# Cross attention: low value parts as zero-padded stationary blocks of 128 columns

## The diff under test

The low values get blocks of 128 columns in which the head's 32 columns hold the values and the other 96 are zero. The matmul with them then has the full width and writes all 128 partitions of the bank. GpSimd zeroes the blocks at the start of the program.

```diff
-    vT_lo = sb("vT_lo", [P, UNITS, LTS, HU, DQ], F16)
+    vT_lo = sb("vT_lo", [P, UNITS, LTS, HU, P], F16)
...
                 nc.tensor.matmul(bank[:], vT_hi[:, u, lt, h, :], lo, start=False, stop=False)
-                nc.tensor.matmul(bank[h * DQ:(h + 1) * DQ, :], vT_lo[:, u, lt, h, :], hi, start=False,
-                                 stop=False).then_inc(s_wd, 1)
+                nc.tensor.matmul(bank[:], vT_lo[:, u, lt, h, :], hi, start=False, stop=False).then_inc(s_wd, 1)
...
                     for v in (vT, vT_hi):
                         nc.gpsimd.memset(v[:, :, :, h, q * DQ:(q + 1) * DQ], 1.0 if q == (h + HU // 2) % HU else 0.0)
+                    nc.gpsimd.memset(vT_lo[:, :, :, h, q * DQ:(q + 1) * DQ], 0.0)
...
-                ins = nc.vector.tensor_tensor(vT_lo[:, u, :, h, :], tiles[:, 0:LTS, h, :],
+                ins = nc.vector.tensor_tensor(vT_lo[:, u, :, h, h * DQ:(h + 1) * DQ], tiles[:, 0:LTS, h, :],
                                               vT_hi[:, u, :, h, h * DQ:(h + 1) * DQ], ALU.subtract)
```

## The program it belongs to

```python
qk = jnp.einsum('bhdq,bhdl->bhql', qh, kh) * scale      # 8 heads of 32 rows
sm = jax.nn.softmax(qk, axis=-1)
ret = jnp.einsum('bhql,bhdl->bhdq', sm, vh)             # changed here: this product
```

## Baseline

| what | value |
|---|---|
| time, median of 2 runs | 484.24 us (483.49 to 484.99) |
| the profiled execution: its time / span of its slowest core | 484.23 us / 482.4 us |
| TensorE / VectorE / ScalarE / GpSimd busy | 85% / 72% / 60% / 46% of the span |
| TensorE's share of the chain that ended last | 57% (VectorE 25%) |
| low-value matmuls, line 1287 | 32, the first at 300.2 us, the last at 402.0 us |
| median of one, as the profile models it | 390 ns |
| memsets of the value blocks, line 1407 | 24 at 0.31 us, 0.25 us apart, from 2.2 to 8.3 us |
| the last GpSimd work before 26 us ends | 16.5 us |

### One profiled run, no edit

How to read it: one execution, slowest core, us unless ns; L and a number is a source line. 1 busy time by engine, 2 the same in 40 slices (tenths; PEclk the granted TensorE clock), 3 DMA queues, 4 the chain that set the end, 5 groups by cost and what they waited for, 6 DMA issues and landing times.

```text
span 482.4 us, 7290 instructions; the slowest of 8 cores (479.5 to 482.4 us)
## 1 busy us (share of the span) xinstructions
PE 412.0 (85%) x2384; PEld 222.6 (46%) x2384; DVE 347.1 (72%) x744; ACT 291.1 (60%) x634; POOL 220.8 (46%) x259
## 2 busy tenths in 40 slices
PE   0588996999999999999966685899997999999871
PEld 0234552655555455555644231234343556767440
DVE  0757577787878966757664678688899387878973
ACT  1656958569496764748362114476866687667561
POOL 9333335333343442424340204435575676757762
PEclk9999998999999999999985896999999999999997
DMA  7644232331405212005001000161000000000001
GB/s 188 195 143 117 74 94 80 128 121 45 144 11 167 73 58 76 1 6 115 2 13 51 4 0 5 50 147 45 1 0 1 1 0 2 1 1 3 22 23 43
DMA packets 15665, 27.18 MB, mean 56 GB/s; under 512 B 2824, under 2 KB 7304, under 8 KB 15500
## 3 DMA queue, kind: packets, MB, share of 16 engines
q1 hardware_dynamic: 15628, 26.72, 19.3%
HBM read 22.50 MB, written 1.05 MB: 49 GB/s over the span
## 4 chain that ended last, share of the span: by engine, by line
PE 57%; DVE 25%; ACT 6%; issue 5%; POOL 3%; DMA 3%; SPq 0%; POOLq 0%; ACTq 0%; DVEq 0%
PE bank L333 19%; PE bank L413 6%; PE bank L378 5%; PE bank L1664 5%; PE bank L1291 4%; DVE r_w L697 3%; PE bank L1675 3%; DVE c_mx L1468 3%; PE bank L1250 3%; PE bank L1268 2%; PE bank L364 2%; DVE r_w L1039 2%; PE bank L398 2%; DMA r_out<-in_ls_hws 2%; DVE r_w L1048 1%
## 5 line engine op out<-in xcount | busy, mean ns | idle before, releaser
L333 PE MATMUL bank<-r_w,r_x_parts 128*128 128x512 f16 x576 | 136.5, 388 | 5.5 <-DVE r_w L697 5.1
L333 PEld LDWEIGHTS bank<-r_w,r_x_parts 128*128 128x128 f16 x576 | 55.0, 99 | 69.8 <-DVE r_w L697 8.3
L1438 POOL TENSOR_TENSOR r_v<-r_scores,r_v 128x512 f16<-128x512 f32 x32 | 39.7, 1244 | 42.0 <-ACT r_scores L1362 31.7
L1468 DVE TENSOR_REDUCE c_mx<-bank 128x1 f32<-128x512 f32 x64 | 42.0, 684 | 19.7 <-PE bank L1250 19.3
L1664 PE MATMUL bank<-r_ctx,r_w 128*128 128x256 f16 x352 | 45.6, 272 | 3.7 <-DVE r_wo L1835 3.0
L413 PE MATMUL bank<-r_wo,r_out_t 128*128 128x512 f16 x192 | 45.6, 387 | 0.8 <-DVE r_out_t L716 0.8
L697 DVE SCALAR_TENSOR_TENSOR r_w<-r_stage,r_w 128x256 f16<-128x256 f32 x64 | 35.2, 603 | 15.2 <-ACT r_w L489 15.1
L1362 ACT ACTIVATE r_scores<-bank 128x512 f32<-128x512 f32 x64 | 37.5, 594 | 11.1 <-PE bank L1268 10.8
L633 POOL TENSOR_TENSOR a_rno<-a_ssq,a_neg_half 128x8 f32<-128x8 f32 x16 | 26.3, 1645 | 36.2 <-DVE a_ssq L725 35.9
L1664 PEld LDWEIGHTS bank<-r_ctx,r_w 128*128 128x128 f16 x352 | 33.1, 98 | 20.3 <-issue 7.7
L652 POOL TENSOR_TENSOR a_ari<-a_ass,a_neg_half 128x4 f32<-128x4 f32 x16 | 18.5, 1153 | 48.9 <-DVE a_ass L755 48.9
(11 more groups left out here) (170 smaller groups left out, 840.9 us busy)
## 6 DMA issues: line engine op xcount, KB each, us to landing
r_stage<-in_w_qg SPq DMA_DIRECT2D x16, 384.0 KB, 3.6
r_stage<-in_w_kv SPq DMA_DIRECT2D x16, 384.0 KB, 4.1
r_stage<-in_w_o SPq DMA_DIRECT2D x16, 256.0 KB, 2.7
r_stacks<-r_ctx SPq DMA_DIRECT2D x48, 32.0 KB, 1.9
r_stage<-in_gate_up_packed SPq DMA_DIRECT2D x2, 704.0 KB, 7.8
r_wo<-in_down_scales SPq DMA_DIRECT2D x1, 1408.0 KB, 11.8
xs<-in_x SPq DMA_DIRECT2D x2, 512.0 KB, 7.3
r_ctx<-in_ctx SPq DMA_DIRECT2D x4, 256.0 KB, 4.6
```

What stands on the lines that cost most here:

```text
L333: ins = nc.tensor.matmul(pp[t][:], xT[a][:, kt, b * T + t * P:b * T + (t + 1) * P], w[k % 2][:, c, kt, kind * 512:(kind + 1) * 512], start ...
L1438: nc.gpsimd.tensor_tensor(w_lo[:, n % W_RING, :], wgt[:, h % 2, lt, :], w_hi[:, n % W_RING, :], ALU.subtract).then_inc(s_wlo, 1)
L1468: nc.vector.tensor_reduce(mx[:, u % 2, j:j + 1], score[j % 2][:], AXX, ALU.max, negate=True).then_inc(s_mx, 1)
```

## Timing with the edit

Run time went down by 0.51%.

The changed kernel takes 482.29 us (median of 30 runs), the kernel before 485.08 us (29 runs, taken beside it). The ratio is 0.9949, 95% interval [0.9936, 0.9961]: 0.51% or 2.5 us less, clear of the noise. Executions of 507 to 538 us, in which cores of one die ran at a lower clock than the others, count in the medians alone and in no ratio or comparison here. The profiled execution took 481.23 us. The head of its page shows hardly anything of it: the same 2384 matmuls, 12 more instructions on GpSimd (the memsets), and TensorE busy for 408.8 us.

A forecast was written before the change was run, and what follows sets the result against it. No single engine was taken to set the pace of cross attention, about 298 to 405 us. Savings of 1.5 us in the last unit and 1.5 us elsewhere, 3 us less, gave 481.2 us, range 478 to 484.5.

The forecast's parts named there:

- The price of a narrow matmul, 0.19 us: At each of the 32 low-value matmuls in cross attention: 128 columns save 0.09 + 0.10, about 0.19 us of TensorE time.
- 6.1 us of TensorE time, 3.6 us of it on the path at most: Cross attention: 32 x 0.19 us saved on TensorE; some 19 of these matmuls on the chain, at most 3.6 us.
- The last unit's 1.5 us: Last unit of cross attention: its eight low-value matmuls lie where TensorE is saturated, so their 1.5 us should survive.
- 1.5 us from the first three units: Rest of the path in cross attention: of 2.1 us, part goes to VectorE's maxima and decoding; 1.5 us counted as saved.
- The memsets cost nothing: Program start: 12 small memsets, about 3 us of GpSimd before 20 us, where it then idles; nothing on the path.
- The way to the other side, a lower granted clock by longer waits: Cross attention: TensorE idles longer, gets the low clock more; two more 1.4 us losses, nothing saved: 487 us; no own chance.

## Afterwards

### Why the prediction was right, and where it was off

The change made the kernel 0.51% faster, 2.5 us of 485 us, where 3 us were forecast. The main cause is shown: with stationary blocks of one width throughout, each of the 32 low-value matmuls costs TensorE 0.19 us less, 6.1 us in all. Not quite half of it shortens the kernel, as VectorE sets the pace for part of the stretch: with two of its three decoding operations left out the same widening shortened the four units by 5.2 us in place of 2.9. With the wide blocks and memsets kept and the matmul alone put back to 32 columns the kernel took 485.42 us, ratio 0.9998 [0.9982, 1.0015] to the kernel before. Below, the four units of cross-attention are numbered 0 to 3; a unit lasts from its first high-value matmul to that of the next, the last one to its last float32 matmul.

- **The price of a narrow matmul, 0.19 us: right.** Its start lay 0.31 us behind its predecessor and its follower 0.32 us behind it; at 128 columns both steps are 0.22 us. The weight load of a narrow matmul began with the matmul itself (both at 319.61 us); at full width it begins with the matmul ahead. Two narrow matmuls of half the length in a row took as long as the one, so the price belongs to the change of width; 64 columns paid it in full (0.30 and 0.34 us). The load itself is no longer for it: 0.09 us with 32 columns, 0.10 us with 128. Whether the price is the load that no longer runs ahead, or a stop of the engine at the change that holds the load back too, no run here separates. The Trainium skill, "TensorEngine Tiling (Array Packing)", Key Properties, says that changing the tiling mode, not just the tile, drains TensorE: by that rule blocks of 32 and of 64 columns both pay on either side, and the traces agree. The Trainium skill, "TensorE: Matmul & The Clock Gate", The mechanism, has TensorE pull a weight load ahead of matmuls in flight when it goes to another row group or to the background weight buffer; the trace agrees, with loads 0.21 us ahead for the wide blocks (315.63 for a matmul at 315.84).
- **6.1 us of TensorE time, 3.6 us of it on the path at most: the right order.** TensorE's busy time in the four units fell by 5.7 us. Between cores on which the low clock cost nothing extra, the four units got 2.9 us shorter (104.1 to 101.2 us), and everything behind them stayed at 77.5 us.
- **The last unit's 1.5 us should survive: this term was mis-sized; 0.89 us did.** The step argued that TensorE was saturated there. It was, before: the chain of work of the last unit then ran through TensorE for most of its length, but with six of the eight narrow matmuls in it, 1.1 us at 0.19. In the changed kernel it leaves TensorE in the middle of the unit, from 391.4 to 397.8 us, behind a feed-forward product whose scaling runs on ScalarE (L1717) and VectorE (L1835); this is read from the chain and not tried (the lines are start, length, what):

```profile
390.07 0.21 PE bank L1287
390.29 0.08 issue
390.37 1.05 PE bank L1664 x8
391.42 0.02 issue
391.44 0.43 ACT r_stage L1717
...
394.43 0.32 DVE r_stage L1835
...
397.19 0.48 DVE r_wo L1835
397.67 0.14 issue
397.81 1.03 PE bank L1664 x8
```

  A busy share near 1 told that TensorE was the limit, not how far behind it the next engine was. Leaving the low-value matmuls out altogether shortened the unit by another 0.1 us only.
- **1.5 us from the first three units: their sum was 1.97 us.** That VectorE would take part of it back was foreseen, in which units was not. Unit 1 gave 1.33 us, almost all that it could; unit 0 gave 0.42 and unit 2 only 0.22. Unit 2 is VectorE's: its decoding, the maxima and the row statistics fill 24.4 of 26.0 us. With VectorE's decoding lightened the same widening saved 1.36 us in unit 2 and 1.23 in unit 0. In unit 0 there is a second fixed wait: the scores of unit 2 wait for the transfers that stack its rows, and start 8.67 us after the first high-value matmul in both kernels (299.21 to 307.88 us before, 300.71 to 309.38 us after; 8.7 to 8.8 us on every core of both), so the two low matmuls ahead of it brought nothing. That it is the transfers is read from their number and times (24 from 300.7 us on, some 0.575 us each on the queue), not tried. That the sum of 2.9 us comes so near to the forecast of 3 is in part luck: 0.6 us too much in the last unit and 0.5 us too little in the others nearly cancel.
- **The memsets cost nothing: right,** within the interval of the kernel with the matmul alone put back, which has them and takes as long as the kernel before.
- **The way to the other side, a lower granted clock by longer waits: it did not come.** Its size was real, but in the other kernel: in the profiled execution of the kernel before seven of eight cores lost 1.3 to 1.7 us to half the clock in unit 0 or unit 2, of the changed one none. This is why the traces show 4.4 us on the median core where the device time has 2.5 us. The other traces lean the same way: with narrow low blocks seven of eight cores (the matmul put back), four (two halves) and five (64 columns) lost 1.1 us or more so; with the low-value matmuls left out it was one. Each is one execution; that the change makes such losses rarer is not shown.

### What to carry to other kernels

Keep the stationary blocks of a stream of matmuls at one width: padded with zeros, the block took the ordinary step of 0.22 us here, and each change of width and back cost 0.19 us. Where a narrow block must stay, put several of that width in a row, so that the change is paid once, as it was here for two halves in a row. Before counting on TensorE time freed in a stage that other engines share, ask how far behind the next engine is: here 5.7 us of busy time freed gave 2.9 us, and the next 7 us, by leaving the low-value matmuls out, 1.5 us within these units. And before comparing a stretch between two traces, compare its parts core by core: a stretch at half the clock made one unit 1.3 to 1.7 us longer on some cores of the same execution.

### What the runs showed of the hardware

- Blocks of 64 columns paid as much as blocks of 32, 0.64 and 0.63 us for both steps against 0.44 at full width; a score matmul of 96 rows beside others of 128 paid nothing (0.22 us).
- A second weight load of the same narrow width, between two halves of one matmul, cost nothing: 0.32 us from the first half to the follower, as with one load.
- The same unit of the same kernel took 26.2 or 27.9 us on different cores of one execution, by where its 3 us at half the clock lay: at 370 to 375 us on the five slow cores, after waits of TensorE for GpSimd and VectorE, at 362 to 368 us on the three quick ones, beside VectorE's work (1.9 of 2 us busy).
